# New issue orders for the steps on four engines of a delta-rule attention block with two norms

**Profiler page.** One profiled execution on the slowest core, in us unless ns is written; L12 is line 12 of the kernel. 1 busy time (PEld: TensorE's weight loads), 2 busy tenths in 40 slices (PEclk: granted clock), 3 DMA queues, 4 the chain that ended last, 5 costly groups with the idle time before them and its releaser, 6 DMA issues.

```text
span 228.9 us, 3557 instructions; the slowest of 8 cores (223.0 to 228.9 us)
## 1 busy us (share of the span) xinstructions
PE 152.4 (67%) x692; PEld 110.0 (48%) x692; DVE 156.1 (68%) x404; ACT 64.8 (28%) x254; POOL 128.3 (56%) x184
## 2 busy tenths in 40 slices
PE   0436846588735928979589981968869887654720
PEld 0334635267513714646436571854655666533710
DVE  1116768907599429976499898678889878672553
ACT  3345233016020250320201251351312633333110
POOL 0041186869898399998799788068884210111000
PEclk9999999799985785999958996799979999995875
DMA  4932210300100042000640035000050130000000
GB/s 80 335 90 44 57 34 11 80 4 11 36 0 0 19 82 52 11 0 1 110 112 0 11 69 140 16 11 0 0 110 20 31 80 11 7 26 23 1 13 11
DMA packets 14182, 10.05 MB, mean 44 GB/s; under 512 B 6512, under 2 KB 12656, under 8 KB 14160
## 3 DMA queue, kind: packets, MB, share of 16 engines
q1 hardware_dynamic: 10080, 7.90, 14.8%
q10 hardware_dynamic: 3888, 1.71, 3.0%
q0 software_dynamic: 192, 0.20, 0.4%
HBM read 2.60 MB, written 0.52 MB: 14 GB/s over the span
## 4 chain that ended last, share of the span: by engine, by line
POOL 26%; DVE 23%; issue 20%; PE 19%; ACT 7%; DMA 1%; DVEq 1%; ACTq 1%; POOLq 0%; SPq 0%
POOL terms L442 8%; POOL pprod L401 6%; PE bank L541 5%; DVE ws L1120 5%; POOL rows L423 4%; POOL solve_tmp L419 4%; PE bank L510 4%; DVE states L1128 3%; PE bank L622 2%; PE bank L523 2%; PE bank L495 2%; DVE terms L442 2%; DMA xa<-x 1%; PE bank L587 1%; DVE solve_tmp L419 1%
## 5 line engine op out<-in xcount | busy, mean ns | idle before, releaser
L541 PE MATMUL bank<-terms,w1s 128*128 128x480 f32 (+7 forms) x128 | 57.5, 582 | 17.4 <-DVE terms L442 15.1
L541 PEld LDWEIGHTS bank<-terms,w1s 128*128 128x128 f32 x128 | 25.6, 218 | 36.1 <-issue 31.8
L1120 DVE TENSOR_TENSOR ws<-kwq,states 128x256 f32<-128x256 f32 x63 | 39.1, 621 | 3.3
L442 POOL TENSOR_TENSOR terms<-left,rows 128x416 f32<-128x416 f32 (+10 forms) x29 | 36.5, 1285 | 3.8 <-DVE rows L423 2.5
L1128 DVE TENSOR_REDUCE states<-ws 128x32 f32<-128x288 f32 x64 | 28.8, 450 | 5.2 <-ACT ws L851 0.9
L442 DVE TENSOR_TENSOR terms<-left,rows 128x512 f32<-128x512 f32 (+7 forms) x19 | 21.8, 1163 | 13.6 <-POOL rows L423 13.6
L401 POOL TENSOR_TENSOR pprod<-rows 128x256 f32<-128x256 f32 (+11 forms) x40 | 27.3, 710 | 0.9 <-PE bank L523 0.5
L419 POOL TENSOR_TENSOR solve_tmp<-pair,rows 128x192 f32<-128x192 f32 (+10 forms) x35 | 21.2, 605 | 4.5 <-ACT pair L794 0.8
L423 POOL TENSOR_TENSOR rows<-rows,solve_tmp 128x192 f32<-128x192 f32 (+10 forms) x35 | 20.2, 577 | 4.4 <-POOL solve_tmp L419 0.5
L523 PE MATMUL bank<-pprod,w1s 128*128 128x144 f32 (+1 forms) x96 | 19.3, 358 | 4.7 <-POOL pprod L401 4.7
L523 PEld LDWEIGHTS bank<-pprod,w1s 128*128 128x128 f32 x96 | 15.9, 214 | 8.4 <-issue 6.9
(11 more groups left out here) (137 smaller groups left out, 277.4 us busy)
## 6 DMA issues: line engine op xcount, KB each, us to landing
kwq<-made_k SPq DMA_DIRECT2D x8, 256.0 KB, 4.7
kwq<-made_k SPq DMA_DIRECT2D x12, 128.0 KB, 2.8
raw<-qkvb SPq DMA_DIRECT2D x16, 64.0 KB, 2.5
w2s<-pack SPq DMA_DIRECT2D x1, 961.5 KB, 8.9
raw<-qkvb SPq DMA_DIRECT2D x26, 32.0 KB, 2.0
cs<-consts SPq DMA_DIRECT2D x1, 801.5 KB, 6.1
u<-made_u ACTq DMA_DIRECT2D x8, 64.0 KB, 3.7
u<-made_u ACTq DMA_DIRECT2D x12, 32.0 KB, 2.0
```

What stands on the lines that cost most here:

```text
L442: tt(terms_of(s, j), left_of(s)[:, :, j, j:].unsqueeze(1).broadcast_to(shape), r[:, :, :, j:j + 1].broadcast_to(shape), ALU.mult).then_inc ...
L541: mm(dst[:, :, :, j:], ident, terms_of(s, j)[:, :, chunks], start=(j == 0), stop=False)
L1120: tt(w[:, :, :, 0:DK], scan_rows(s, at).unsqueeze(1).broadcast_to(shape), previous[:, :, C:].unsqueeze(2).broadcast_to(shape), ALU.mult).t ...
```

**Old kernel.**

| what | value |
|---|---|
| time, median of 3 runs | 230.76 us (229.86 to 231.45) |
| span of the profiled execution, slowest core | 228.9 us (cores 223.0 to 228.9) |
| DVE busy | 156.1 us, 68% |
| POOL busy | 128.3 us, 56% |
| PE busy | 152.4 us, 67% |
| ACT busy | 64.8 us, 28% |
| chain that ended last, by engine | POOL 26%, DVE 23%, issue 20%, PE 19%, ACT 7% |
| idle of DVE before its `terms` | 13.6 us, released by POOL `rows` (L423) |
| idle of PE before its sums of `terms` | 15.1 us, released by DVE `terms` |

**Computes.**

```python
def delta_rule(q, k, v, beta):
    def step(Sm, inp):
        qi, ki, vi, bi = inp
        Sk = jnp.einsum('bhkv,bhk->bhv', Sm, ki)
        upd = ki[..., :, None] * (vi - Sk)[..., None, :]
        Sm = Sm + bi[..., None, None] * upd
        oi = jnp.einsum('bhkv,bhk->bhv', Sm, qi)
        return (Sm, oi)
...
# _L0_attn_ref: 16 heads, D 128, F 512
x = rmsnorm(hidden_states, ln1)
q = l2norm(jax.nn.silu(x @ Wq).reshape(B, S, H, dk))
k = l2norm(jax.nn.silu(x @ Wk).reshape(B, S, H, dk))
v = jax.nn.silu(x @ Wv).reshape(B, S, H, dk)
beta = jax.nn.sigmoid(x @ Wb)
o = delta_rule(q, k, v, beta).reshape(B, S, D)
h = hidden_states + o @ Wo
y = rmsnorm(h, ln2)
h = h + jax.nn.silu(y @ Wg) * (y @ Wu) @ Wd
...
# _L0_ffn_ref: x rounded to float8_e4m3fn, times an fp8 weight, plus bias
...
x = L0_attn_hidden_states   # (16, 512, 128)
x = _layernorm(x + _L0_attn_ref(x, ...), axis=-1)
x = _layernorm(x + _L0_ffn_ref(x, ...), axis=-1)
```

**Change tried.** The four strings are replaced. Every engine issues the same steps, with the same operands, semaphores and waits; only their order differs. Lines of the strings that are left out are marked.

```diff
--- before.py
+++ after.py
@@ -72,49 +72,50 @@
 C_COLS = OWN_AT + P * TQ + TQ - 1
 PE_ORDER = (
-    "x.0 proj.0 x.1 proj.0 proj.1*2 x.2 proj.2*2 x.3 keys.0*4 proj.3*2 keys.1*4 terms.0*5 x.4 proj.4*2 lanes.0*4 x.5 "
-    "keys.2*4 terms.1*2 proj.5*2 terms.1*3 read.0 wo.0 z.0 terms.2 keys.3*3 yT.0 keys.3 terms.2*4 gu.0*3 terms.3*5 "
-    "gu.0 read.1 gu.1*4 wo.1 terms.4*5 down.0*2 down.1*2 terms.5*5 keys.4*2 yT.1 keys.4*2 gu.2*2 w.0 gu.2*2 z.1 gu.3 "
-    "xq.0 gu.3*3 down.2*2 lin.0 read.2 down.3 wo.2 down.3 keys.5*3 yT.2 keys.5 gu.4*4 terms.6 z.2 terms.6 gu.5*4 "
...
-    "gu.7 wo.4 gu.7*3 down.6*4 w.2 down.7*4 yT.4 lin.2 gu.8*4 gu.9*4 z.4 down.8*2 down.9*2 read.5 w.3 xq.3 lin.3 xq.4 "
-    "wo.5 w.4 yT.5 lin.4 gu.10*4 z.5 gu.11*4 down.10*2 down.11*2 w.5 xq.5 lin.5 "
+    "x.0 x.1 proj.0*2 proj.1*2 x.2 proj.2*2 keys.0*4 x.3 proj.3*2 keys.1*4 terms.0*2 x.4 terms.0*3 lanes.0*2 "
+    "proj.4*2 lanes.0 keys.2*2 x.5 keys.2*2 terms.1*5 lanes.0 read.0 wo.0 proj.5*2 keys.3*4 z.0 yT.0 terms.2*5 "
+    "gu.0*2 terms.3*5 gu.0*2 gu.1*4 down.0*2 down.1*2 terms.4*2 read.1 terms.4*3 wo.1 terms.5*5 keys.4*4 xq.0 yT.1 "
+    "gu.2*4 read.2 z.1 wo.2 gu.3*4 down.2 keys.5*4 yT.2 down.2 down.3*2 gu.4*4 w.0 gu.5*2 terms.6*5 gu.5*2 z.2 "
...
+    "xq.2 lin.1 read.4 down.6*2 wo.4 down.6*2 down.7*4 w.2 yT.4 lin.2 gu.8*4 gu.9*4 z.4 down.8*2 down.9*2 xq.3 "
+    "read.5 xq.4 wo.5 w.3 z.5 lin.3 yT.5 gu.10*4 gu.11*4 down.10*2 down.11*2 w.4 lin.4 w.5 xq.5 lin.5 "
 )
 ACT_ORDER = (
-    "sqx.0 sqx.1 xn.0 xT.0 xn.1 qkv.0*4 sqx.2 xT.1 qkv.1*2 sqx.3 sqx.4 qkv.1 sqx.5 qkv.1 xn.2 sq.0 xT.2 xn.3 qkv.2 "
-    "xn.4 qkv.2*3 sq.1 kb.0 v.0 coef.0 xT.3 sq.2 left.0 v.1 kb.1 left.0*7 left.1 coef.1 qkv.3*3 left.1 qkv.3 xT.4 "
-    "made.0*2 u.0*2 qkv.4 sq.3 u.0 left.1 u.0 qkv.4 left.1*3 qkv.4*2 left.1 v.2 u.0 left.1 xn.5 u.0 coef.2 xT.5 u.0*2 "
-    "kb.2 qkv.5 sq.4 qkv.5*2 left.2*5 qkv.5 oT.0 left.2 made.1*2 h.0 send.1 left.2 h.0 left.2 send.1 kb.3 u.1 v.3 y.0 "
-    "u.1 send.1 left.3*3 send.1 left.3 yT.0 coef.3 sq.5 left.3 made.2*2 u.1 left.3*2 u.1 gate.0 left.3 made.3*2 "
...
-    "gate.11 w.5 out.4 xq.5 out.5 "
+    "sqx.0 sqx.1 sqx.2 sqx.3 sqx.4 sqx.5 xn.0 xn.1 xT.0 xT.1 qkv.0*4 qkv.1*4 xn.2 xn.3 sq.0 sq.1 v.0 v.1 xT.2 coef.0 "
+    "qkv.2*4 left.0*2 kb.0 left.0 xn.4 left.0*5 xT.3 qkv.3 sq.2 coef.1 left.1 qkv.3*3 left.1*6 sq.3 made.0*2 xT.4 "
+    "xn.5 qkv.4*2 left.1 qkv.4*2 kb.1 kb.2 sq.4 left.2*3 v.2 xT.5 u.0*2 coef.2 left.2 u.0*6 left.2*4 oT.0 v.3 "
+    "made.1*2 send.1 kb.3 send.1 h.0 qkv.5 h.0 y.0 send.1*2 left.3*5 coef.3 yT.0 qkv.5*3 sq.5 u.1*4 made.2 left.3 "
+    "made.2 gate.0 gate.1 made.3*2 left.3*2 send.2*3 u.2 send.2 u.2 oT.1 v.4 u.2*2 made.4*2 w.0 h.1*2 kb.4 made.5*2 "
...
+    "yT.4 gate.8 w.3 gate.9 u.5 out.2 w.4 xq.3 oT.5 xq.4 h.5*2 y.5 yT.5 gate.10 gate.11 out.3 w.5 out.4 xq.5 out.5 "
 )
 POOL_ORDER = (
-    "rows.1*2 pairs.1*8 terms.0*4 solve.1*10 rows.2*2 solve.1 pairs.2*8 solve.1*3 terms.1*5 solve.2*11 rows.3 solve.2 "
-    "rows.3 solve.2 pairs.3 solve.2 pairs.3*7 h.0 terms.2*5 solve.3*14 terms.3*5 rows.4*2 pairs.4*2 h.1 pairs.4*3 "
-    "ln1.0 pairs.4*3 rows.5*2 pairs.5*4 solve.4*4 pairs.5 solve.4*3 pairs.5*3 solve.4*2 h.2 solve.4*5 solve.5 ln1.1 "
-    "terms.4*2 solve.5*4 terms.4*3 solve.5*7 ln2.0 solve.5*2 terms.5*3 ln1.2 terms.5*2 h.3 ln2.1 ln1.3 ln2.2 ln2.3 "
+    "rows.1*2 pairs.1*8 terms.0 solve.1 terms.0*2 solve.1*2 terms.0 solve.1*2 rows.2*2 solve.1 pairs.2 solve.1 "
+    "pairs.2*4 solve.1 pairs.2 solve.1 pairs.2*2 solve.1*5 terms.1*5 solve.2*8 rows.3*2 solve.2 pairs.3*2 solve.2 "
+    "pairs.3 solve.2 pairs.3 solve.2 pairs.3*2 solve.2 pairs.3*2 solve.2 h.0 terms.2*3 solve.3 terms.2*2 solve.3*13 "
+    "terms.3*5 rows.4*2 pairs.4 ln1.0 pairs.4*7 rows.5*2 h.1 pairs.5*2 solve.4*4 pairs.5*2 solve.4*2 pairs.5*2 "
+    "solve.4*4 pairs.5 solve.4*2 pairs.5 solve.4 h.2 solve.4 terms.4*2 solve.5*2 terms.4 solve.5*2 ln1.1 terms.4*2 "
+    "solve.5*10 terms.5*2 h.3 terms.5 ln1.2 terms.5*2 ln2.0 ln2.1 ln1.3 ln2.2 ln2.3 "
 )
 DVE_ORDER = (
-    "x.0*7 x.1*7 w2.0*2 qk.0*10 rows.0*2 pairs.0*8 qk.1*10 w2.0 solve.0*14 qk.2 terms.0 qk.2*7 terms.0*2 qk.2*2 "
-    "terms.0 w2.0*2 scan.0*2 scan.1 qk.3*4 scan.1 terms.1 scan.2*2 terms.1 qk.3 scan.3*2 w2.0 qk.3*2 scan.4 qk.3*2 "
-    "scan.4 terms.1 scan.5 qk.3 scan.5 scan.6*2 scan.7 w2.0*2 qk.4*2 scan.7 qk.4 w2.0 terms.2*2 qk.4*7 terms.2 "
-    "scan.8*2 scan.9*2 w2.0 scan.10*2 qk.5 scan.11*2 qk.5 scan.12*2 scan.13*2 scan.14*2 qk.5*3 scan.15*2 qk.5 act.0 "
-    "qk.5 terms.3*3 qk.5 act.1 qk.5 scan.16*2 scan.17*2 qk.5 scan.18*2 scan.19 ln1.0 scan.19 scan.20 ln1.0 scan.20 "
-    "scan.21*2 scan.22*2 shift1.0 scan.23 quant.0 scan.23 quant.0 scan.24*2 scan.25*2 scan.26*2 quant.0 scan.27*2 "
-    "scan.28*2 quant.0 scan.29*2 act.2 quant.0 scan.30*2 scan.31*2 ln2.0*2 act.3 scan.32*2 scan.33*2 scan.34*2 ln1.1 "
...
-    "ln2.1 act.6*2 shift2.1 scan.56*2 scan.57 h.4 scan.57 h.4 scan.58 act.7 scan.58 h.4 act.7 h.4 scan.59 h.4*2 "
-    "scan.59 h.4 scan.60 ln1.3*2 scan.60 ln1.3*2 ln2.2 scan.61 act.8 shift1.3 scan.61 ln2.2 quant.3 scan.62 ln2.2 "
-    "act.9 scan.62 quant.3 scan.63 ln1.4 ln2.2 ln1.4*2 quant.3 ln1.4 scan.63 ln1.4 shift2.2 ln1.4*4 quant.3 ln1.4 "
-    "quant.3 quant.4*5 ln2.3*4 h.5*3 shift2.3 h.5*4 ln2.4*5 act.10 ln2.4*4 act.11 ln2.4 ln1.5*10 quant.5*5 ln2.5*10 "
+    "x.0*7 x.1*2 w2.0*9 x.1*5 w2.0 qk.0*9 qk.1 qk.0 qk.1 rows.0*2 qk.1 pairs.0*2 qk.1 pairs.0*6 qk.1*6 solve.0*14 "
+    "qk.2*2 terms.0*4 qk.2*8 qk.4*2 qk.3 qk.4 qk.3 qk.4 qk.3*2 qk.4*2 qk.3*4 terms.1*3 qk.4 scan.0*2 scan.1*2 "
+    "scan.2*2 qk.3 scan.3*2 scan.4*2 scan.5*2 scan.6*2 qk.3 scan.7*2 terms.2*3 qk.4 qk.5*3 scan.8*2 scan.9*2 "
+    "scan.10*2 scan.11*2 scan.12*2 scan.13*2 qk.4 qk.5*5 qk.4 act.0 scan.14*2 scan.15 act.1 scan.15 terms.3*3 "
+    "scan.16*2 scan.17*2 ln1.0*2 scan.18*2 scan.19*2 scan.20 qk.5*2 scan.20 scan.21*2 scan.22*2 scan.23*2 scan.24 "
+    "shift1.0 scan.24 scan.25 quant.0*4 scan.25 scan.26*2 scan.27*2 scan.28*2 scan.29*2 scan.30 quant.0 scan.30 "
+    "scan.31*2 scan.32*2 scan.33*2 scan.34*2 scan.35 act.2 scan.35 scan.36*2 scan.37 act.3 scan.37 scan.38*2 "
...
+    "scan.60 quant.3 scan.61 act.9 scan.61 quant.3 scan.62 ln1.4*2 shift2.2 ln1.4*3 scan.62 ln1.4 quant.3 ln1.4*2 "
+    "scan.63 ln1.4 quant.3 ln1.4 quant.3 scan.63 quant.4*5 h.5*7 ln2.3*4 act.10 shift2.3 act.11 ln1.5*3 ln2.4 ln1.5 "
+    "ln2.4 ln1.5 ln2.4 ln1.5 ln2.4 ln1.5 ln2.4 ln1.5 ln2.4 ln1.5 ln2.4 ln1.5 ln2.4*2 quant.5 ln2.4 quant.5*4 "
+    "ln2.5*10 "
 )
```

**Estimate beforehand.** GpSimd's stream was taken to bound the kernel up to about 121 us, VectorE's ordered stream from there to the last segment; 7 of 8 us reach the end, norms and overlap about cancel: 230.8 - 7 = 223.8; predicted 223.5 us, range 218 to 229.

**Outcome.** The kernel now needs 4.7% more time.

| | before | after |
|---|---|---|
| time, median | 231.1 us (229.9 to 232.3) | 242.5 us (240.2 to 243.6) |
| ratio | | 1.047, 95% interval 1.039 to 1.055 |
| span of the profiled execution | 228.9 us (cores 223.0 to 228.9) | 241.1 us (cores 228.4 to 241.1) |
| granted TensorE clock, by core | 0.876 to 0.890 | 0.808 to 0.893 |
| DVE busy | 156.1 us | 143.9 us |

What follows compares the result with a forecast made beforehand.

Steps and rivals of the forecast that it cites:

- Both of GpSimd's waits are gone: Before GpSimd builds rows two segments on: its waits for sums of segments 0 and 1, 1.42 and 3.72 us, vanish.
- Gaps give 2 us, so GpSimd's terms of segment 2 start 7 us earlier: In GpSimd's solve: woven pair products hide about 2 us of gaps; terms of segment 2, at 91.61 us, start 7 earlier.
- VectorE's terms of segment 3 at 106.5, chunk 16 at 113 us: On VectorE: these terms move from 112.44 to about 106.5 us, scan chunk 16 from 121.27 to near 113, 8 us earlier.
- The named way to a slower time: After chunk 7: segment 2's solve ending after 84 us idles VectorE some 10 us, giving about 234 us; slower: chance 0.08.
- Behind chunk 16 VectorE's work is the same, so 7 of 8 us reach the end: From scan chunk 16 to the end: VectorE's work is unchanged, so about 7 of the 8 us gained reach the end.
- The regrouped norms of the last segment give up to 1 us: In the last segment: regrouping its norms gains up to 1 us.
- Denser overlap of GpSimd and VectorE takes 1 us back: Where GpSimd and VectorE run together: they slow each other, and denser overlap costs about 1 us.

**Why the prediction was wrong.**

**The main cause.** The new order of VectorE puts the row norms of segment 4 (the norms of its query and key rows, from ScalarE's squares) ahead of its terms of segment 1 and of scan chunk 0. They need rows that at that point are still being projected, copied and squared, and as VectorE runs its steps in order, it waited 16.16 us there on the slowest core. Its terms of segment 1 started at 72.96 us, 11.3 us after the solve that they need was done; before, they had started 0.3 us after it. TensorE's sums of these terms were closed at 81.5 us, and GpSimd, idle since 75.3, could go on only at 84.92, as the last norm step of its own rows stands behind chunk 6 on VectorE. Moving the seven norm steps of segment 4 behind chunk 7, and nothing else, took the kernel from 242.5 to 234.6 us, 7.9 of the 11.4 us lost; as ratios to the kernel before, from 1.047 to 1.028. Putting six of them ahead of the terms of segment 1 in the kernel before (with ScalarE's squares one place forward) made that 3.7% slower (2.5 to 4.9%), at 237.5 us.

**"Both of GpSimd's waits are gone" (gain of 1.42 + 3.72 us).** This is the step that failed. The prediction followed the waits for TensorE's sums, and took the inputs of the VectorE steps that moved forward as ready. It never asked when the rows of segments 2 to 5 arrive. In the profile before, VectorE's wait for their squares is 0.4 us in total, because the old order asked for them late; in the new order it is 29.2 us. On the slowest core GpSimd's two waits became 1.36 and 9.61 us, both for the last step of a row norm on VectorE, and on six of eight cores the first is a wait of 2.0 to 3.7 us for TensorE's sums after all. The 3.72 us also stood on two of the eight cores only, the two slowest at that point; four cores had nothing to gain there.

**"Gaps give 2 us, so GpSimd's terms of segment 2 start 7 us earlier".** They started at 97.94 us on the slowest core against 91.61, and 5.3 us later on the mean. Already the solve of segment 1 ended later, at 61.65 against 59.26 us: norm steps of segment 2 ahead of VectorE's first terms waited 2.67 us for their squares too, and these terms started at 41.05 instead of 36.56 us. The weave itself seems to give something: from the solve's first step to its last GpSimd took 19.1 us before, and 20.6 after with 3.15 us of terms now in between, so about 1.6 us less for the same work. That is an estimate from the two slowest cores, and no run tried the weave alone.

**"VectorE's terms of segment 3 at 106.5, chunk 16 at 113 us".** Measured 125.80 and 131.84 on the slowest core; on the mean of the cores chunk 16 came at 126.1 instead of 117.5 us. Chunk 8 carried a second delay. The new orders project segment 5 27 us later (ScalarE's last activation of it ends near 104 us instead of 77), and that holds chunk 8 in two ways. VectorE's norm steps of segment 5 stand ahead of chunk 8 and waited 8.79 us, until 111.38. And on SyncE the copies of segment 5's rows stand ahead of the copies of keys that chunk 8 needs: these were issued at 109.26 us instead of 83.1, though the keys had been ready since 88.4. With such copies landing 2.8 us after their issue, as the page of the profile has it, that is 112.1 us (an estimate), and chunk 8 started at 112.61; the two ways ended almost together. With only that projection moved late in the kernel before, where the norm steps of segment 5 stay behind chunk 8, the second way alone made it 3.9% slower (2.4 to 5.5%), 237.0 us. In the kernel after, moving it forward gave 3.5 us (239.0 us), but on top of the later norms of segment 4 only 0.8 (233.8 against 234.6 us, within the intervals): of the 5.3 us that chunk 8 came sooner 2.3 were left at chunk 16. The two delays overlap and don't add.

**The named way to a slower time came true.** The prediction said that if the solve of segment 2 ended later than 84 us, VectorE would idle some 10 us after chunk 7, for a time of about 234 us, and gave slower times a chance of 0.08. The solve ended at 95.99 us on the slowest core and at 91.2 on the mean, and VectorE idled 10.72 us ahead of its terms of segment 2. The missing rows account for part of it: with the norms of segment 4 late the solve ended at 87.5 us on the mean, against 80.1 in the kernel before, and VectorE still idled 5.61 us. That remainder was in the prediction's own account, which has pair products ahead of the end of that solve. The idle time alone did not set chunk 8 on the slowest core, as the terms were done at 101.1 us and the second delay went on to 112.1. Whether the kernel gains with chunk 8 ahead of the terms of segment 2, as in the old order, was not tried.

**"Behind chunk 16 VectorE's work is the same, so 7 of 8 us reach the end".** This step held within 1 us: from chunk 16 to the end the kernel before took 107.9 us on the mean of the cores and the kernel after 108.7. Inside that stretch work moved. From chunk 48 to chunk 63 the time rose from 24.1 to 32.6 us on the mean; on the slowest core by 9.4 us, of which 4.7 are more work of VectorE and the rest more waiting, 3.20 us of it for the gate of segment 3's MLP. Moving that activation step away gained nothing (ratio 1.026 with it moved, 1.024 without); VectorE waited 3.39 us for another product of TensorE instead.

**What stays open.** With both edits, the norms of segment 4 late and the projection of segment 5 forward, the kernel is still 2.4% slower than the one before (0.9 to 3.8%). On the mean of the cores 2.4 of the 3.7 us that are left are there by chunk 16. A start that is 4 us late is in every kernel with the new orders (VectorE's first terms at 39.6 to 40.0 us against 35.8), and fits as their source, but no run put those first steps back. TensorE's own order behind chunk 48 was not tried either.

**"The regrouped norms of the last segment give up to 1 us".** From chunk 63 to the end took 30.2 us before and 27.3 after, on the mean of the cores. Most of these 2.9 us is no gain: on the slowest core VectorE's busy time there fell from 14.8 to 12.4 us, as work of it now stands ahead of chunk 63. What the regrouping gives by itself, no run shows.

**"Denser overlap of GpSimd and VectorE takes 1 us back".** The opposite shows. The same 404 instructions kept VectorE busy for 143.9 instead of 156.1 us: the 63 multiplications of the scan took 34.0 us instead of 39.1. GpSimd's 40 pair products took 25.8 instead of 27.3 us.

**What to carry to other kernels.**

When a change only reorders in-order streams, take every step that moves forward and ask when its input lands, back through the copy and the engine that issues it; the profile of the old order shows such a wait as near zero just because nobody asked early. A copy queue is such a stream too: check what stands ahead of a segment's copies on the engine that issues them. Don't add up delays from in-order streams before asking which of them hide each other: two parts that cost 3.7% and 3.9% alone were in a kernel that was 4.7% slower in all. And don't read a stretch as slower or faster from one milestone's time alone, without the work that an engine had done by then: chunk 48 came early in a kernel that ended late.

**What the runs showed of the hardware that was not expected.**

The eight cores of one execution drifted apart. In the kernel before their spans are 223.0 to 228.9 us, in the kernel after 228.4 to 241.1, with granted TensorE clocks of 0.808 to 0.893. The new order has TensorE's projection of segment 4 in the chain that VectorE waits for, so the clock gets in. The same projection on core 7 (228.4 us) and on core 3 (241.1 us) of the kernel after, from the timeline of PE:

```profile
51.94 1.11 PE L511 MATMUL bank<-xT,wqkvb 128*128 128x128 f32 x8
```

```profile
55.48 2.02 PE L511 MATMUL bank<-xT,wqkvb 128*128 128x128 f32 x8
```

Between 53 and 59 us core 3 had a granted clock of 0.50, which is the lower of its two levels, 1.2 GHz, with TensorE busy all the time; in the 6 us before, at 1.00, it had been busy for 2.6. Core 7 had 1.00 from 50 to 56 us. Core 7's VectorE came through the norms of segment 4 4.3 us sooner than the 65.19 of core 3:

```profile
60.87 1.16 DVE L1094 TENSOR_REDUCE ss<-sq 128x16 f32<-128x128 f32 x3 [13.39 <-ACT sq L772]
```

Over 50 to 74 us cores 3 and 5, the two slowest of the eight (241.1 and 240.8 us), had 0.70 and 0.71, the other six 0.86 each. Their chunk 8 started at 112.61 and 112.14 us, that of the others at 103.5 to 107.9.

With the norms of segment 4 behind chunk 7 the clocks still ranged from 0.830 to 0.886, but the spans only from 228.4 to 232.2 us. This holds over the executions: from the fastest core to the slowest it was 8.9 to 12.7 us in the four of the kernel after and 3.8 to 6.7 in the four with that one edit. As the time is that of the slowest core, part of what the edit gives is the smaller spread: the slowest core gained 7.8 us on the mean of four executions, all cores together 4.5. That the clock makes all of the spread, no run shows.
